# Attention with a routed feed-forward: four projections moved to steps of their own and divided, later layer-norm tiles spread over the batch

**Profile.** One profiled execution on the slowest core, in us unless ns is written; L12 is line 12 of the kernel. 1 busy time (PEld: TensorE's weight loads), 2 busy tenths in 40 slices (PEclk: granted clock), 3 DMA queues, 4 the chain that ended last, 5 costly groups with the idle time before them and its releaser, 6 DMA issues.

```text
span 619.7 us, 14486 instructions
## 1 busy us (share of the span) xinstructions
PE 562.0 (91%) x4959; PEld 295.9 (48%) x4960; DVE 479.5 (77%) x872; ACT 417.6 (67%) x791; POOL 251.1 (41%) x399
## 2 busy tenths in 40 slices
PE   4569999999999998889999999997999999999885
PEld 2223332432332332233233333335999999999422
DVE  7998898798788889999988898996545445454684
ACT  2333878787886785677687788887666566665694
POOL 4261007006204400712686586763444444444420
PEclk9755999999999999999999999999999999999999
DMA  6454552760671465145047228312222222221582
GB/s 193 126 112 104 105 114 65 142 115 5 155 124 41 105 119 98 39 108 102 32 116 147 71 58 170 107 37 62 66 61 64 64 64 60 65 63 53 143 222 64
DMA packets 64045, 58.22 MB, mean 94 GB/s; under 512 B 7100, under 2 KB 59836, under 8 KB 62636
## 3 DMA queue, kind: packets, MB, share of 16 engines
q1 hardware_dynamic: 59672, 48.63, 35.1%
q0 software_dynamic: 4320, 8.89, 4.8%
HBM read 28.78 MB, written 28.32 MB: 92 GB/s over the span
## 4 chain that ended last, share of the span: by engine, by line
PE 63%; ACT 13%; DVE 13%; issue 5%; DMA 2%; SPq 1%; POOL 1%; ACTq 0%
PE ps L654 15%; PE ps L600 13%; PE ps L565 12%; ACT probs L734 10%; PE ps L666 8%; DVE negm L966 7%; PE ps L512 4%; PE ps L484 2%; PE ps L578 2%; ACT ctx_sb L790 1%; PE ps L649 1%; PE ps L508 1%; PE ps L479 1%; PE ps L491 1%; DMA q_st<-mrow 1%
## 5 line engine op out<-in xcount | busy, mean ns | idle before, releaser
L734 ACT ACTIVATE probs<-ps 128x512 f32<-128x512 f32 x512 | 279.7, 598 | 92.6 <-PE ps L565 88.1
L966 DVE TENSOR_REDUCE negm<-ps 128x2 f32<-128x1024 f32 x256 | 308.8, 1221 | 35.0 <-PE ps L578 27.3
L578 PE MATMUL ps<-k_st,q_st 48*128 48x512 bf16 x512 | 170.8, 402 | 7.7 <-DVE negm L966 7.7
L565 PE MATMUL ps<-q_st,k_st 51*128 51x512 bf16 x512 | 170.5, 388 | 6.7 <-DMA q_st<-mrow 0.9
L600 PE MATMUL ps<-probs,v_st 128*32 128x256 f32 x2048 | 164.3, 393 | 10.0 <-ACT ctx_sb L790 4.7
L654 PE MATMUL ps<-xn,probs 128*118 128x128 f32 x852 | 104.7, 272 | 0.0
L1308 POOL DMA_INDIRECT results<-v_stage,y_to x71 | 68.2, 960 | 86.8 <-DVE v_stage L1138 84.5
L565 PEld LDWEIGHTS ps<-q_st,k_st 51*128 51x128 bf16 x512 | 39.5, 93 | 128.8 <-ACT probs L734 94.2
L654 PEld LDWEIGHTS ps<-xn,probs 128*118 128x118 f32 x852 | 98.4, 182 | 0.0
L1145 DVE TENSOR_TENSOR parts<-rest,ps 118x384 f32<-118x384 f32 x71 | 39.3, 554 | 75.4 <-PE ps L654 68.6
L600 PEld LDWEIGHTS ps<-probs,v_st 128*32 128x32 f32 x2048 | 41.2, 108 | 90.3 <-issue 83.0
(11 more groups left out here) (153 smaller groups left out, 470.0 us busy)
## 6 DMA issues: line engine op xcount, KB each, us to landing
terms<-parts SPq DMA_DIRECT2D x32, 192.0 KB
q_st<-terms SPq DMA_DIRECT2D x14, 384.0 KB, 5.8
k_st<-terms SPq DMA_DIRECT2D x14, 384.0 KB, 9.4
slots<-blank SPq DMA_DIRECT2D x12, 387.0 KB, 6.9
xt<-slots SPq DMA_DIRECT2D x71, 64.5 KB, 1.8
terms<-parts SPq DMA_DIRECT2D x32, 128.0 KB
w_sb<-in_w SPq DMA_DIRECT2D x16, 176.0 KB
x_sb<-in_x SPq DMA_DIRECT2D x8, 256.0 KB, 4.8
```

What stands on the lines that cost most here:

```text
L565: nc.tensor.matmul(score_bank(b, s, j), k_st[par][own, h // 2, kb * P:(kb + 1) * P], q_st[par][own, h // 2, :], start=True, stop=True).the ...
L578: last = nc.tensor.matmul(ps_m[:, 2 * half + hh, :], q_st[mb][own, 2 * mg + pr, qb * P:(qb + 1) * P], k_st[mb][own, 2 * mg + pr, :], start ...
L734: nc.scalar.activation(probs[:, n % 8, :], score_bank(b, s, j), ACT.Exp, scale=float(HD) ** -0.5).then_inc(probs_made, 1)
L966: nc.vector.tensor_reduce(negm[:, g % 2, qb, 2 * pr:2 * pr + 2], ps_m[:, 2 * half:2 * half + 2, :], axis=AX.X, op=ALU.max, negate=True).th ...
```

**Old kernel.**

| what | value |
|---|---|
| time, median of 3 (lowest to highest) | 626.46 us (622.67 to 629.8) |
| profiled execution: its time, its span | 621.42 us, 619.7 us |
| busy over the span: PE, DVE, ACT, POOL | 562.0, 479.5, 417.6, 251.1 us |
| busy in 60 us from 336 us on: PE, DVE, ACT | 57.81, 53.70, 47.49 us |
| chain that ended last | PE 63%, ACT 13%, DVE 13%, issue 5% |
| one exponential tile (L734, ACT) | 598 ns |
| one reduction of a half-step's maxima (L966, DVE) | 1221 ns |
| one rope product (L951, DVE, 128x512) | 690 ns |

**Computes.**

```python
xn = _layernorm(x, axis=-1)
# attention on xn
q, k, v = proj(W_Q), proj(W_K), proj(W_V)            # (B, 16, 512, 8)
q = q * cos + _rotate_half(q) * sin
k = k * cos + _rotate_half(k) * sin
attn = softmax(einsum('bhqd,bhkd->bhqk', q, k) / sqrt(8))
ctx = einsum('bhqk,bhkd->bhqd', attn, v)
# feed-forward on xn: softmax router, top 2 of 8 experts, y = sum w * (silu(x W1) * (x W3)) W2
x = x + ctx_merged @ W_O.T + y
```

**Modification.** Projections stood in slot B of step 10, slots A and B of step 11 and slot A of step 12; they stand in slot A of steps 7, 8, 11 and 12. For batches 0 and up, six kinds of shared work (xnT, ctxT and the four projections) are issued in two halves of 256 columns: the first between the first maxima product and the second score, the second in the old place after values(0). A step that follows a use in slot B isn't divided. A divided projection is two matmuls of 256 columns with the same weights, where it was one of 512. The tiles of layer norm for the batches from 3 on go from steps 6, 7, 8, 9 to steps 5, 9, 13, 15.

```diff
--- before.py
+++ after.py
@@ -65,11 +65,12 @@
 
 USES = [
     (0, "A", "xnT", 2), (1, "A", "maxT", 1), (2, "A", "ctxT", -1), (2, "B", "v0", 2), (3, "A", "ctxnT", -1),
-    (4, "A", "out", -1), (4, "B", "v1", 2), (5, "A", "maxT", 2), (6, "A", "ctxT", 0), (9, "A", "maxT", 3),
-    (10, "A", "ctxT", 1), (10, "B", "q", 2), (11, "A", "qrot", 2), (11, "B", "k", 2), (12, "A", "krot", 2),
+    (4, "A", "out", -1), (4, "B", "v1", 2), (5, "A", "maxT", 2), (6, "A", "ctxT", 0), (7, "A", "q", 2),
+    (8, "A", "qrot", 2), (9, "A", "maxT", 3), (10, "A", "ctxT", 1), (11, "A", "k", 2), (12, "A", "krot", 2),
     (13, "A", "maxT", 4), (14, "A", "ctxT", 2),
 ]
 PER_BATCH = len(USES)
+HALVED = ("xnT", "ctxT", "q", "qrot", "k", "krot")
 LATE = 2
 ROUTE = B - LATE - 3
 USES.append((14, "B", "count", 0))
@@ -101,6 +102,7 @@
 
 FIRST_BANK = {"xnT": 7, "v0": 0, "v1": 1, "q": 2, "qrot": 3, "k": 4, "krot": 5}
 
+NORM_STEPS = (5, 9, 13, 15)
 SHARES = [(0, NT), (NT, 3 * NT), (TILES - LATE * NT, TILES), (3 * NT, TILES - LATE * NT)]
 IDENTITY = 3
 CONSTANTS = IDENTITY + 16
@@ -289,6 +291,10 @@
                 when = [u[:2] for u in USES]
             return [u for u, w in zip(USES, when) if w == (s, slot) and active(b, u)]
 
+        def in_halves(b, s, u):
+
+            return b >= 0 and u[2] in HALVED and not (s and uses(b, s - 1, "B"))
+
         def pipeline(eng, step, experts):
 
 
@@ -462,38 +468,44 @@
             pe.wait_ge(w_loaded, 7 * 16)
             pe.wait_ge(consts, IDENTITY)
 
-            def shared(b, u, d):
-                kind, rel = u[2], u[3]
-                n = use_no(b, kind, rel, d)
-                misc = bank(b, kind)
+            def wait_for_bank(b, kind, rel, n):
+
                 if kind == "qrot" and b == -2:
                     pe.wait_ge(rot_made, 1)
                 if b < 0 and kind in FIRST_BANK and kind != "xnT":
                     pe.wait_ge(misc_emptied, ORDER[(b, "xnT", 2)] + 1)
                 elif ORDER[(b, kind, rel)] > 0:
                     pe.wait_ge(misc_emptied, n)
+
+            def shared(b, u, d, half=None):
+                kind, rel = u[2], u[3]
+                n = use_no(b, kind, rel, d)
+                misc = bank(b, kind)
+                blocks = range(NT) if half is None else range(2 * half, 2 * half + 2)
+                if half != 1:
+                    wait_for_bank(b, kind, rel, n)
                 if kind == "maxT":
                     pe.wait_ge(max_split, at(GROUPS * b + rel + 1, GROUPS, d))
                     dst = misc.bitcast(BF16)
-                    for qb in range(NT):
+                    for qb in blocks:
                         last = nc.tensor.transpose(dst[0:3 * G, qb * P:(qb + 1) * P],
                                                    msplit[:, qb].rearrange("p g t -> p (g t)"), ident_bf[:])
                 elif kind == "ctxT":
                     pe.wait_ge(ctx_copied, at(GROUPS * b + rel + 1, GROUPS, d))
-                    for qb in range(NT):
+                    for qb in blocks:
                         last = nc.tensor.transpose(misc[:, qb * P:(qb + 1) * P],
                                                    ctx_sb[:, qb * P:(qb + 1) * P], ident[:])
                 elif kind == "ctxnT":
-                    for qb in range(NT):
+                    for qb in blocks:
                         last = nc.tensor.transpose(misc[:, qb * P:(qb + 1) * P], ctxn[:, qb, :], ident[:])
                 elif kind == "out":
-                    for qb in range(NT):
+                    for qb in blocks:
                         last = nc.tensor.matmul(misc[:, qb * P:(qb + 1) * P], ctxnT[:, qb * P:(qb + 1) * P],
                                                 woT[:], start=True, stop=True)
                 elif kind == "xnT":
                     if b + rel < B - LATE:
                         pe.wait_ge(xn_made, at(b + rel + 1, 1, d))
-                    for t in range(NT):
+                    for t in blocks:
                         row = xn[:, t, :] if b + rel < B - LATE else rows[:, NT * (b + rel) + t, 0:D]
                         last = nc.tensor.transpose(misc[:, t * P:(t + 1) * P], row, ident[:])
                 elif kind == "count":
@@ -509,8 +521,10 @@
                                                 xnT[:, (t0 + t) * P:(t0 + t + 1) * P], wvg[:], start=True, stop=True)
                 else:
                     w = {"q": wqT, "qrot": wqr, "k": wkT, "krot": wkr}[kind]
-                    last = nc.tensor.matmul(misc[:], w[:], xnT[:], start=True, stop=True)
-                last.then_inc(misc_filled, 1)
+                    cols = slice(P * blocks[0], P * (blocks[-1] + 1))
+                    last = nc.tensor.matmul(misc[:, cols], w[:], xnT[:, cols], start=True, stop=True)
+                if half != 0:
+                    last.then_inc(misc_filled, 1)
 
             def late_rows():
 
@@ -603,13 +617,16 @@
                     if half == 1:
                         last.then_inc(pv_done, 1)
 
+                halved = [u for u in uses(b, s, "A") if in_halves(b, s, u)]
                 score(0)
                 maxima(0, 1)
+                for u in halved:
+                    shared(b, u, d, 0)
                 score(1)
                 maxima(0, 0)
                 values(0)
                 for u in uses(b, s, "A"):
-                    shared(b, u, d)
+                    shared(b, u, d, 1 if u in halved else None)
                 if b == -1 and s >= STEPS - NT:
                     late_router(2 * kb)
                 score(2)
@@ -973,8 +990,8 @@
                     reduce(0)
                 if (b, s) == (-2, 0):
                     layer_norm(-2, 0)
-                if 6 <= s < 10 and 0 <= b + 1 < B - LATE - 2 and b >= 0:
-                    layer_norm(b + 1, d, (s - 6,))
+                if s in NORM_STEPS and 0 <= b < B - LATE - 3:
+                    layer_norm(b + 1, d, (NORM_STEPS.index(s),))
                 if (b, s) == (-1, 14):
                     layer_norm(0, d)
                 if (b, s) == (-2, 6):
```

**Outcome.** Change in run time: +2.7%.

The kernel after takes 643.43 us (median of 4 runs, 642.65 to 645.04), where the kernel before takes 626.67 us in the same comparison: ratio 1.0271, 95% interval 1.0233 to 1.031. It is slower by 2.7%, some 17 us, and far above the range that was given.

What follows compares the result with a forecast made beforehand. It took TensorE as nearly full (57.81 of 60 us from 336 us on). Five steps would save 1.03 us, taken as 0.65 us a batch over six batches, 4 us: 626.5 - 4 = 622.5 us, between 612 and 631 us.

Steps and rivals of the forecast that it cites:

- a parting of those scores: In steps with a half projection: it parts two scores, one reason to expect less than the full 1.03 us; no separate size.
- The step that the forecast gain rested on: Steps 7, 8, 11 and 12, one projection each: if they go at TensorE's pace, each takes 2.23 + 1.05 = 3.28 us.
- TensorE's pace: A step bounded by TensorE alone: 2.23 us, left of step 11's 4.33 us without its two projections of 1.05 us each.
- That step 10 may fall back to waiting without its projection: Step 10 keeps its transposes, 3.86 - 1.05 = 2.81 us, but may wait again; one reason to expect less than 1.03 us.
- the forecast gain of 4 us: Projections moved into steps with some slack: 0.65 us a batch, over the six batches that prepare a later one.
- Layer norm: The moved layer norm tiles: nothing counted for them in the forecast time.
- The way to a slower kernel: Divided projections load weights twice; if no load hides, 9 us more, about 631 us; slower by over 1% had chance 0.16.

**Why the prediction was wrong.**

**The main cause** is the division of the ctxT transposes (four blocks of a finished group's context), which the prediction had no term for. The first two of the four now stand ahead of the step's second score, while ScalarE is still to copy the row maxima of the step before out of the one bank that all shared work uses. That copy comes on ScalarE behind the last exponential of the step before, which the second score waits for too. So TensorE has all it needs for the score and still waits out the copy, 0.45 us of it in the chain each time; over 28 such waits TensorE is idle for 14.4 us. Adding this early wait alone to the kernel before, with no work moved, took 636.8 us, ratio 1.019 (1.0121 to 1.026). With the transposes whole again and all else as changed the kernel took 629.29 us, ratio 1.0067 (1.0037 to 1.0096), against 1.0271 with the full change.

**TensorE runs its queue in order, and the prediction treated the earlier place as free.** It said that the change removes no work and moves projections, and counted a half put between two scores as no more than a parting of those scores. It didn't ask which wait moved with each half. For the projections none that costs does: TensorE is idle at most 0.1 us in all ahead of the matmuls of each of the four. For ctxT one does. In the trace after TensorE stands idle for 0.51 us until the first pair starts at 352.42 us, with neither a score nor a values matmul in between. The Trainium skill, page "PSUM — Partial Sum Buffer", section "Engine vs sequencer instructions", says that matmuls start and complete in program order. The trace agrees: the second score, whose exponential had ended by 351.93 us in the chain, starts behind that pair, at 352.79 us.

**How much of it is wait, and how much is division, is settled only within bounds.** Two pairs of transposes take 0.44 + 0.37 us where four take 0.59 us, 0.22 us x 32 = 7 us. Dividing ctxT alone in the kernel before gave a ratio of 1.0227, only 0.4 points above the wait alone. Putting the first pair behind the second score in the kernel after brought its idle wait from 14.4 to 0.7 us and the ratio from 1.0271 to 1.016. So the early wait costs 1.1 to 1.9 points of the 2.7, by whether it is taken away or added, and the breaking up into pairs 0.4 to 0.9 points.

**The step that the forecast gain rested on failed too: steps with one projection each don't go at TensorE's pace.** The prediction took 2.23 + 1.05 = 3.28 us for each of steps 7, 8, 11 and 12. With only the places changed and nothing divided they took 3.51, 3.69, 3.51 and 3.69 us. A projection gives ScalarE and VectorE 1.05 us to catch up, and that lasts for one half-step (two scores, two maxima products and half of the values): the half-step behind it took 1.11 us, the next 1.34 us again. In steps 8 and 12, which end a group, the next one is longer still, as the values behind it wait for ScalarE's copy of the finished context. The trace of the kernel before held such a step already: step 12 had one projection, in the very slot that it keeps, and took 360.64 - 356.95 = 3.69 us, not 3.28 us. Before, the four projections stood in four half-steps in a row, and each had already bought one fast half-step: projection and half-step together took 2.16 to 2.17 us, four times, just as with the new places. Spreading them out moved the fast half-steps, and made no more of them.

**That step 10 may fall back to waiting without its projection** held: 3.04 us where TensorE's pace would be 2.81 us. Together these five steps took 17.44 us with the new places, where the prediction had 15.93 us and the same batch in the kernel before had 16.96 us. Over the whole kernel the new places, layer norm included, gave 625.68 us against 625.55 us, ratio 1.0005 (0.9969 to 1.0041): the forecast gain of 4 us isn't there. Layer norm was counted as nothing; it wasn't tried by itself.

**The way to a slower kernel was named with the wrong culprit.** The prediction priced the doubled weight loads at 9 us if none hides, 631 us. Dividing the projections and xnT cost 3.6 us (629.29 against 625.68 us, with intervals that just overlap). A divided projection takes 2 x 0.63 us in the chain against 1.05 us, 0.21 us more, where two more loads of 0.189 us would be 0.38 us: a little over half of that shows. The Trainium skill, page "TensorE: Matmul & The Clock Gate", section "LDWEIGHTS (loading the stationary operand)", gives the columns divided by 1.2 as a load's nanoseconds, by which 128 columns would take an estimated 107 ns. For these 32-bit weights the trace shows a median of 189 ns and none under 186 ns, and the measurement decides.

**What to carry to other kernels.**

Before a piece of work is issued earlier in the queue of an engine that runs in order, list the waits that go with it, and ask for each what its last releaser does just then; a wait that was covered by other work where it stood holds up all that follows where it stands now. A piece of filler work that goes through a shared buffer inherits the emptying of that buffer, even where its own data are long ready. And spreading lumps of work over a pipeline gains only where the slack between them isn't already taken up behind each lump: look at how long the step after a lump stays fast.

**What the runs showed that wasn't expected.**

ScalarE's copy of 12 partitions by 512 takes 559 ns, nearly as long as an exponential of 128 by 512, which takes 600 ns. So the emptying of the bank by a tiny tile costs a full slot of ScalarE, and it is the end of this slot that TensorE waited for.

With the wait alone added to the kernel before, TensorE waits 14.5 us for the copy, and the kernel takes 11 us longer (636.8 against 625.55 us): most of this idle time is lost for good, though TensorE waits for exponentials and VectorE for maxima elsewhere.
